# Weights and tokens in loading order, and coefficients that land in the mixing blocks

## The chip, the cores and the metric

The kernel runs on one core of a Trainium2 chip. The metric is the device time of one execution in microseconds (us), as the median of several runs.

## The reference

The program is two transformer-like layers on `x` of shape (8, 32, 64, 128). The change acts in the first mixer, a spherical-harmonic convolution, together with the load of `x`. Cut to that part, it is:

```python
x_ft = _sht(x)                     # layer-normed x; real FFT over 128, Legendre sum over 64: [b, i, l, m]
top = jnp.einsum('bixy,ioxy->boxy', x_ft[:, :, :32, :32], w1)    # complex, i = o = 32, b = 8
bot = jnp.einsum('bixy,ioxy->boxy', x_ft[:, :, -32:, :32], w2)
out_ft[:, :, :32, :32] = top
out_ft[:, :, 32:, :32] = bot
x = x + _isht(out_ft)
```

Behind it come a token rule on 16-wide one-hot fields, a spiking attention block and a mixture of eight experts. The diff does not touch those.

## The kernel before

The spectral mixer is a row of blocks with a barrier between them. The first (analysis) block loads `x` in eight batches, takes layer-norm statistics, transposes, does the Fourier and the Legendre product on TensorE and stores the coefficients to DRAM in four quarters, which ScalarE issues. The mixing block takes eight chunks of four degrees l. For each it loads coefficients with i on 32 partitions, builds a block with VectorE (lower degrees, `w1`) and ScalarE (upper degrees, `w2`) by copying the coefficients and adding their rotated rows (-imaginary, real), multiplies it with the weights in two halves of 16 matmuls, and takes each half out of PSUM and stores it. Weights for the first four chunks are loaded during analysis; those of each later chunk are loaded when the chunk four earlier has been mixed. The synthesis block then reads the mixed coefficients back. The order around the change is set by these stores and loads through DRAM and by the barriers.

Of the kernel before, what the change touches and what calls it, by code (L numbers as in the profile page):

```python
# [14 lines left out]
F32 = mybir.dt.float32  # L15
# [19 lines left out]
LW = 8  # L35
WS = 2
# [17 lines left out]
def spectral_tables():  # L54
# [20 lines left out]
    for i in range(2):  # L75
# [17 lines left out]
        "token_row": (np.arange(NTILES)[None, :] * P + np.arange(P)[:, None]).astype(np.int32),  # L93
# [11 lines left out]
def build(nc, t, out):  # L105

    with ExitStack() as ctx:
# [12 lines left out]
        x_view = t["x"].rearrange("b (hp ip) w c -> b (ip w) hp c", ip=2)  # L120
# [6 lines left out]
        mixed = spectral_conv(nc, t, sb, pb, sem, x_sb, ident, minus_half, x_view, routing, par_rows, s_par)  # L127
# [77 lines left out]
def spectral_conv(nc, t, sb, pb, sem, x_sb, ident, minus_half, x_view, routing, par_rows, s_par):  # L205

    spectral_w = [t["L0_conv_w1r"], t["L0_conv_w1i"], t["L0_conv_w2r"], t["L0_conv_w2i"]]


    coef = nc.dram_tensor("coefficients", [M // MQ, H, L, MQ * RB], F32, kind="Internal").ap()  # L210
# [3 lines left out]
    with ExitStack() as both:  # L214
        wc = sb("wc", [P, WS, O, LW, M], at=both)
        s_w = [sem(f"mix_weights_{k}") for k in range(WS)]
        s_wq = [sem(f"mix_weights_late_{k}") for k in range(WS * LW // LQ)]
        w_late = [w.rearrange("i o (k l) m -> k i o (l m)", l=LQ) for w in spectral_w]
        w_view = [w.rearrange("i o (k l) m -> k i o (l m)", l=LW) for w in spectral_w]

        def load_w(eng, chunk):
            slot = chunk % WS
            for g in range(4):
                eng.dma_start(wc[32 * g:32 * g + 32, slot].rearrange("i o l m -> i o (l m)"), w_view[g][chunk]).then_inc(s_w[slot], 16)


        def load_late(eng, n):
            k = n % (WS * LW // LQ)
            at = n * LQ % LW
            for g in range(4):  # L230
                eng.dma_start(wc[32 * g:32 * g + 32, k * LQ // LW, :, at:at + LQ, :].rearrange("i o l m -> i o (l m)"), w_late[g][n])\
                    .then_inc(s_wq[k], 16)

        with ExitStack() as a:
# [7 lines left out]
            token = sb("token", [P, NTILES], I32, at=a)  # L242
# [7 lines left out]
            s_token = sem("a_token_rows_loaded")  # L250
# [12 lines left out]

            with nc.Block() as block:
                @block.sync
                def _(sp):
                    sp.dma_start(ident[:, :], t["identity"]).then_inc(s_const, 16)
                    sp.dma_start(efwd[:, :], t["fourier_forward"]).then_inc(s_const, 16)
                    sp.dma_start(token[:, :], t["token_row"]).then_inc(s_token, 16)
                    for b in range(B):  # L270
                        if b >= 2:
                            sp.wait_ge(s_x[b % 2], 16 * (b // 2))
                        sp.dma_start(x_sb[:, b * HP:(b + 1) * HP, 0:C], x_view[b]).then_inc(s_x[b % 2], 16)
# [3 lines left out]
                    for n in range(WS):  # L277
                        load_w(sp, n)
                    for k in range(2):
                        sp.wait_ge(s_cw[k], 32)  # L280
# [34 lines left out]
                def _(pool):  # L315
# [6 lines left out]
                    pool.wait_ge(s_token, 16)  # L322
# [3 lines left out]
                    nc.gpsimd.memset(x_sb[:, :, ROW + 1], 0.0)  # L326
                    nc.gpsimd.tensor_copy(x_sb[:, :, ROW].bitcast(I32), token[:, :])
# [48 lines left out]
                def _(act):  # L376
# [10 lines left out]
                    def quarter(q):  # L387
                        if q < 2:
                            return c1[:, q]
                        done = f_sb[:, (q - 2) * MQ:(q - 1) * MQ].rearrange("p m q r b -> p (m q r b)")  # L390
                        return done.rearrange("p (ih m f) -> p ih m f", ih=HP, m=MQ)

                    for m2 in range(M // 2):
                        n = 2 * m2 // MQ
                        k = n % 2
                        act.wait_ge(s_leg, m2 + 1)
                        ml = 2 * m2 % MQ
                        nc.scalar.activation(quarter(n)[:, :, ml:ml + 2, :].rearrange("p ih m f -> p m ih f"),
                                             ps_l[:, m2 % 2].rearrange("p m (ih f) -> p m ih f", ih=HP), ACT.Copy)\
                            .then_inc(s_c1, 1)  # L400
                        if ml + 2 == MQ:
                            act.wait_ge(s_c1, m2 + 1)
                            act.dma_start(coef[2 * m2 // MQ].rearrange("(ih ip) l f -> (ip l) ih f", ip=2),
                                          quarter(n).rearrange("p ih m f -> p ih (m f)")).then_inc(s_cw[k], 16)


        with ExitStack() as a:
            coefc = sb("coefc", [P, 2, M // MQ, LQ, MQ, RB], at=a)
            sblk = sb("sblk", [P, 2, LQ, M, 2 * RB], at=a)
            mo = sb("mo", [P, 2, 2, LQ * M // 4, 16], at=a)  # L410
            ps_m = pb("ps_m", [P, 2, M // 2, P], at=a)
            s_cc = [sem("coefficients_loaded_0"), sem("coefficients_loaded_1")]
            s_zero = sem("m_blocks_zeroed")
            s_sd = sem("m_lower_blocks")
            s_sa = sem("m_upper_blocks")
# [12 lines left out]
            with nc.Block() as block:  # L428
                @block.sync
                def _(sp):  # L430
                    for n in range(WS * LW // LQ, NCH):
                        sp.wait_ge(s_mm, n - WS * LW // LQ + 1)
                        load_late(sp, n)
# [5 lines left out]
                def _(pool):  # L439
                    nc.gpsimd.memset(sblk[:, 1], 0.0).then_inc(s_zero, 1)  # L440

                @block.vector
                def _(dve):
                    nc.vector.memset(sblk[:, 0], 0.0).then_inc(s_zero, 1)
                    dve.wait_ge(s_zero, 2)

                    def blocks(n):
                        k = n % 2
# [21 lines left out]
                    blocks(0)  # L470
                    for n in range(NCH):
                        if n + 1 < NCH:
                            blocks(n + 1)
# [3 lines left out]
                def _(act):  # L477
                    def load_coef(n):
                        need(act, s_sd, 2 * (n - 1))
                        need(act, s_sa, 2 * (n - 1))  # L480
                        for half in range(2):
                            base = coef.rearrange("q i l f -> i q (l f)")
                            off = (half * L2 + n * LQ) * MQ * RB
                            act.dma_start(coefc[64 * half:64 * half + 32, n % 2].rearrange("i q l m f -> i q (l m f)"),
                                         base[:, :, off:off + LQ * MQ * RB]).then_inc(s_cc[n % 2], 16)

                    load_coef(0)
                    load_coef(1)
                    act.wait_ge(s_zero, 2)

                    def blocks(n):
                        k = n % 2
                        act.wait_ge(s_cc[k], n // 2 * 32 + 32)
                        need(act, s_mm, n - 1)
                        for l in range(LQ):
                            dst = sblk[64:128, k, l, :, RB:2 * RB].rearrange("p (q m) f -> p q m f", q=M // MQ)
                            src = coefc[64:96, k, :, l]
                            nc.scalar.activation(dst[0:32], src, ACT.Copy)
                            nc.scalar.activation(dst[32:64, :, :, 0:B], src[:, :, :, B:RB], ACT.Copy, scale=-1.0)
                            ins = nc.scalar.activation(dst[32:64, :, :, B:RB], src[:, :, :, 0:B], ACT.Copy)  # L500
                            if l % 2:
                                ins.then_inc(s_sa, 1)

                    def evacuated(n):
# [3 lines left out]
                        for j in range(4):  # L508
                            rows = slice(32 * j, 32 * j + 32)
                            ins = nc.scalar.activation(mo[rows, k, :, M // 2:M, :],  # L510
                                                       ps_m[rows, 1].rearrange("p t (o op j) -> p op t o j", op=2, j=4)[:, :, :, :, j],
# [3 lines left out]
                    blocks(0)  # L515
                    load_coef(2)
                    for n in range(NCH):
                        if n + 1 < NCH:
                            blocks(n + 1)
                        if n + 3 < NCH:  # L520
                            load_coef(n + 3)
# [1450 lines left out]
```

## Time and profile before

| what | value |
| --- | --- |
| median of 3 runs | 1293.12 us (1289.17 to 1298.66) |
| profiled execution, span of its instructions | 1289.1 us (run of 1289.17 us the nearest of the three) |
| TensorE busy | 991.3 us (77%) |
| VectorE busy | 857.2 us (66%) |
| ScalarE busy | 653.0 us (51%) |
| GpSimd busy | 562.6 us (44%) |
| DMA, whole span | 93.12 MB in 111892 packets, mean 72 GB/s |
| mean granted TensorE clock | 0.851 of full |

A busy time is a sum over instructions of one engine, and a share is of the whole span. These are averages over stages with different limits. The mixer takes about the first sixth of the span, and there the 16 DMA engines move between 154 and 263 GB/s in nearly every fortieth of the span, against 20 to 60 GB/s in most of the rest.

### The profile page before, as it was taken

How to read it: one execution, taken by the hardware profiler on the slowest of the kernel's cores; microseconds unless marked ns; L12 is line 12 of the kernel's file. 1: busy time of each engine (PE TensorE's matmuls, PEld its weight loads, DVE VectorE, ACT ScalarE, POOL GpSimd, SP SyncE). 2: the span in 40 equal slices, each digit the busy share in tenths (PEclk: the TensorE clock that was granted, in tenths of full speed). 3: DMA queues.
4: the chain of work that ended last, by engine and by line, in shares of the span. 5: the costliest groups of instructions: out<-in, count | busy, mean ns of one | idle time of the engine just before them, and what ended most of it. 6: DMA issues, size and time to landing. Idle time of an engine off the chain costs nothing. (4 is left out here: it accounts for less than half of the span.)

```text
span 1289.1 us, 23769 instructions
## 1 busy us (share of the span) xinstructions
PE 991.3 (77%) x6627; PEld 835.3 (65%) x6628; DVE 857.2 (66%) x2738; ACT 653.0 (51%) x1398; POOL 562.6 (44%) x730
## 2 busy tenths in 40 slices
PE   9948756876677676868676353099999999999997
PEld 7838744654455564656565243088888888888886
DVE  7707633666579898897984756066666666666665
ACT  3427732454858877686755332044444444444443
POOL 3410000121122565755664668535555555555553
PEclk9968977977878878777787555599999999999999
DMA  9997966940010010000000001101111111111110
GB/s 263 229 249 154 240 164 156 269 118 20 20 50 20 20 45 23 29 15 23 21 16 27 20 24 35 61 23 44 42 48 48 50 41 48 46 50 48 49 34 7
DMA packets 111892, 93.12 MB, mean 72 GB/s; under 512 B 7980, under 2 KB 100524, under 8 KB 111049
## 3 DMA queue, kind: packets, MB, share of 16 engines
q1 hardware_dynamic: 83753, 62.28, 20.5%
q0 software_dynamic: 9056, 17.33, 4.1%
q10 hardware_dynamic: 19008, 12.59, 3.7%
q8 instruction: 37, 0.61, 0.2%
q14 instruction: 38, 0.31, 0.1%
HBM read 55.61 MB, written 38.32 MB: 73 GB/s over the span
## 5 line engine op out<-in xcount | busy, mean ns | idle before, releaser
L1734 POOL DMA_INDIRECT out_dram<-res,index x155 | 155.1, 1000 | 215.9 <-DVE res L1800 188.1
L1843 ACT ACTIVATE sil<-ps_h 128x512 f32<-128x512 f32 x155 | 92.5, 597 | 253.1 <-PE ps_h L1895 253.1
L1765 DVE TENSOR_TENSOR act_rows<-ps_h,sil 128x512 f32<-128x512 f32 x155 | 107.2, 692 | 131.9 <-ACT sil L1843 131.9
L1914 PE MATMUL ps_y<-r_raw,aT 128*128 x1240 | 163.8, 275 | 0.0
L161 POOL DMA_INDIRECT slots<-x_sb,r_pos x128 | 131.1, 1025 | 51.2 <-issue 36.0
L1914 PEld LDWEIGHTS ps_y<-r_raw,aT 128*128 128x128 f32 x1240 | 150.7, 192 | 0.1
L1893 PE MATMUL ps_h<-r_raw,uTh 128*128 x310 | 136.5, 440 | 1.9 <-DVE uTl L1759 1.6
L1894 PE MATMUL ps_h<-r_raw,uTh 128*128 x310 | 123.6, 399 | 0.0
L1895 PE MATMUL ps_h<-r_raw,uTl 128*128 x310 | 121.9, 393 | 0.0
L1093 PE MATMUL ps_q<-wqkv,zT 128*128 128x256 f32 x256 | 114.8, 541 | 0.0
L1205 POOL TENSOR_TENSOR x_sb<-x_sb,sy 128x256 f32<-128x256 f32 x64 | 43.7, 683 | 137.0 <-ACT sy L1351 136.8
L1093 PE MATMUL ps_q<-zT,wqkv 128*128 128x128 f32 x256 | 73.2, 379 | 31.6 <-DVE ps_q L1061 17.6
L202 POOL TENSOR_TENSOR e_tmp<-e_tmp,minus_half 128x16 f32<-128x16 f32 x16 | 46.8, 2924 | 110.0 <-DVE e_tmp L186 109.9
L1329 ACT ACTIVATE sig_q<-ps_q,under_one 128x768 bf16<-128x768 f32 x64 | 57.4, 896 | 71.5 <-PE ps_q L1093 71.5
L1903 PE MATMUL ps_a<-ident,act_rows 128*128 128x128 f32 x620 | 92.8, 272 | 0.1
L1849 ACT ACTIVATE aT<-ps_a 128x512 f32<-128x512 f32 x155 | 91.8, 592 | 1.0 <-PE ps_a L1903 1.0
L1903 PEld LDWEIGHTS ps_a<-ident,act_rows 128*128 128x128 f32 x620 | 77.0, 140 | 21.4 <-DVE act_rows L1765 0.5
L1093 PEld LDWEIGHTS ps_q<-zT,wqkv 128*128 128x128 f32 x256 | 55.2, 267 | 52.4 <-ACT zT L1299 19.5
L535 PE MATMUL ps_m<-wc,sblk 128*128 128x128 f32 x512 | 66.1, 294 | 28.5 <-ACT sblk L500 13.6
L535 PEld LDWEIGHTS ps_m<-wc,sblk 128*128 128x128 f32 x512 | 64.4, 209 | 30.7 <-issue 22.2
L1061 DVE SCALAR_TENSOR_TENSOR ps_q<-sig_q,ps_q 128x768 f32<-128x768 bf16 x56 | 54.5, 974 | 35.2 <-ACT sig_q L1329 35.1
L1093 PE MATMUL ps_o<-spk,kvm 128*128 128x64 bf16 x256 | 21.0, 212 | 73.8 <-DVE ps_o L1080 72.8
(242 smaller groups left out, 2459.5 us busy)
## 6 DMA issues: line engine op xcount, KB each, us to landing
slots<-zero SPq DMA_DIRECT2D x4, 2652.0 KB, 23.6
pay<-slots SPq DMA_DIRECT2D x39, 272.0 KB, 2.8
coefc<-coefficients ACTq DMA_DIRECT2D x16, 256.0 KB, 6.3
mixed<-mo ACTq DMA_DIRECT2D x16, 256.0 KB, 8.8
gin<-mixed SPq DMA_DIRECT2D x16, 256.0 KB, 14.9
r_raw<-in_L_ffn_W SPq DMA_DIRECT2D x8, 508.0 KB
out_dram<-res,index POOLq DMA_INDIRECT x155, 2.2
pana<-in_legendre_analysis SPq DMA_DIRECT2D x1, 2048.0 KB, 12.3
```

The source lines that it names most:

```text
L161: nc.gpsimd.indirect_dma_start(slots, bass.IndirectOffsetOnAxis(at, 0), x_sb[:, tile, :], None).then_inc(self.s_sc, 16)
L535: ins = nc.tensor.matmul(ps_m[:, half, t, :], sblk[:, n % 2, l, m:m + 4].rearrange("p m f -> p (m f)"), wc[:, c % WS, :, n * LQ % LW + l, ...
L1093: return nc.tensor.matmul(out, lhs, rhs, start=first, stop=True, skip_group_check=True)
L1734: nc.gpsimd.indirect_dma_start(out_rows, bass.IndirectOffsetOnAxis(at, 0), res[:, m % RES, :], None, bounds_check=TOKENS - 1, oob_is_err=F ...
L1765: nc.vector.tensor_tensor(act_rows[:, k], ps_h[:, k, :, DFF:], sil[:, k], ALU.mult).then_inc(s_act, 1)
L1843: nc.scalar.activation(sil[:, k], ps_h[:, k, :, 0:DFF], ACT.Silu).then_inc(s_sil, 1)
L1849: nc.scalar.activation(aT[:, k, :], ps_a[:, :], ACT.Copy).then_inc(s_ac, 1)
L1893: nc.tensor.matmul(dst, hi, upper_w[:, :, col], start=True, stop=False)
L1894: nc.tensor.matmul(dst, hi, lower_w[:, :, col], start=False, stop=False)
L1895: ins = nc.tensor.matmul(dst, lo, upper_w[:, :, col], start=False, stop=True)
L1903: ins = nc.tensor.transpose(ps_a[:, h * P:(h + 1) * P], act_rows[:, k, h // 2, (h % 2) * P:(h % 2 + 1) * P], ident[:, :])
L1914: ins = nc.tensor.matmul(dst, aT[:, k, (2 * e + h) * P:(2 * e + h + 1) * P], raw[:, 4 + h, col], start=(h == 0), stop=(h == 1))
```

## The change

The host hands over two new arrays. `token_rows` holds `x` with its eight payload columns (the row number among them) in the order of the partitions, and `mixing_weights` holds the weights as eight chunks of [128 partitions, 16 KB in one piece]. Before, a weight load covered 32 partitions in pieces of 1 KB (of 512 B for the later chunks), four loads to a set. The order of the coefficient tensor in DRAM becomes [i, l, quarter of m, ...], so that a load writes its 32 rows straight into the block (`sblk`, now three slots); the engines write only the 32 rotated rows. In the matmul the weights become the stationary operand and the blocks the moving one, and the order of rows in `mixed` follows. All stores of coefficients and mixed results, and the coefficient loads, go from ScalarE's queue to SyncE's. The diff, cut to its core:

```diff
-LW = 8
-WS = 2
+WS = 4
+SB = 3
...
-    coef = nc.dram_tensor("coefficients", [M // MQ, H, L, MQ * RB], F32, kind="Internal").ap()
+def spectral_conv(nc, t, sb, pb, sem, x_sb, ident, minus_half, routing, par_rows, s_par):
+
+    coef = nc.dram_tensor("coefficients", [H, L, M // MQ, MQ * RB], F32, kind="Internal").ap()
 
     mixed = nc.dram_tensor("mixed", [2, L2, P, M // 4 * 16], F32, kind="Internal").ap()
 
     with ExitStack() as both:
-        wc = sb("wc", [P, WS, O, LW, M], at=both)
+        wc = sb("wc", [P, WS, LQ, M // 4, P], at=both)
         s_w = [sem(f"mix_weights_{k}") for k in range(WS)]
-        s_wq = [sem(f"mix_weights_late_{k}") for k in range(WS * LW // LQ)]
-        w_late = [w.rearrange("i o (k l) m -> k i o (l m)", l=LQ) for w in spectral_w]
-        w_view = [w.rearrange("i o (k l) m -> k i o (l m)", l=LW) for w in spectral_w]
-
-        def load_w(eng, chunk):
-            slot = chunk % WS
-            for g in range(4):
-                eng.dma_start(wc[32 * g:32 * g + 32, slot].rearrange("i o l m -> i o (l m)"), w_view[g][chunk]).then_inc(s_w[slot], 16)
-
-
-        def load_late(eng, n):
-            k = n % (WS * LW // LQ)
-            at = n * LQ % LW
-            for g in range(4):
-                eng.dma_start(wc[32 * g:32 * g + 32, k * LQ // LW, :, at:at + LQ, :].rearrange("i o l m -> i o (l m)"), w_late[g][n])\
-                    .then_inc(s_wq[k], 16)
+
+        def load_w(eng, n):
+
+            eng.dma_start(wc[:, n % WS].rearrange("p l m k -> p (l m k)"), t["mixing_weights"][n]).then_inc(s_w[n % WS], 16)
...
                     for b in range(B):
                         if b >= 2:
                             sp.wait_ge(s_x[b % 2], 16 * (b // 2))
-                        sp.dma_start(x_sb[:, b * HP:(b + 1) * HP, 0:C], x_view[b]).then_inc(s_x[b % 2], 16)
+                        sp.dma_start(x_sb[:, b * HP:(b + 1) * HP, :], t["token_rows"][b]).then_inc(s_x[b % 2], 16)
                     sp.dma_start(pana[:, :, :], t["legendre_analysis"].rearrange("p (m q) -> p m q", m=M)).then_inc(s_pana, 16)
                     for n, name in enumerate(("lin_b", "bn_g", "bn_b", "bn_m", "bn_v")):
                         sp.dma_start(par_rows[4 * n:4 * n + 4, :], t[f"L1_conv_{name}"]).then_inc(s_par, 16)
                     for n in range(WS):
                         load_w(sp, n)
+                    for q in range(M // MQ):
+                        sp.wait_ge(s_c1, (q + 1) * MQ // 2)
+                        sp.dma_start(coef.rearrange("(ih ip) l q f -> (ip l) q ih f", ip=2)[:, q],
+                                     quarter(q).rearrange("p ih m f -> p ih (m f)")).then_inc(s_cw[q % 2], 16)
                     for k in range(2):
                         sp.wait_ge(s_cw[k], 32)
...
-                        if ml + 2 == MQ:
-                            act.wait_ge(s_c1, m2 + 1)
-                            act.dma_start(coef[2 * m2 // MQ].rearrange("(ih ip) l f -> (ip l) ih f", ip=2),
-                                          quarter(n).rearrange("p ih m f -> p ih (m f)")).then_inc(s_cw[k], 16)
...
-            coefc = sb("coefc", [P, 2, M // MQ, LQ, MQ, RB], at=a)
-            sblk = sb("sblk", [P, 2, LQ, M, 2 * RB], at=a)
-            mo = sb("mo", [P, 2, 2, LQ * M // 4, 16], at=a)
+            sblk = sb("sblk", [P, SB, 2, LQ, M, RB], at=a)
+            mo = sb("mo", [P, 2, 2, LQ * M // 4, RB], at=a)
...
-                    for n in range(WS * LW // LQ, NCH):
-                        sp.wait_ge(s_mm, n - WS * LW // LQ + 1)
-                        load_late(sp, n)
+                    def load_coef(n):
+                        for half in range(2):
+                            sp.dma_start(sblk[64 * half:64 * half + H, n % SB, half].rearrange("i l m f -> i (l m f)"),
+                                         coef[:, half * L2 + n * LQ:half * L2 + (n + 1) * LQ].rearrange("i l q f -> i (l q f)"))\
+                                .then_inc(s_cc[n % SB], 16)
+
+                    for n in range(SB):
+                        load_coef(n)
+                    for n in range(NCH):
+                        if n + SB < NCH:
+                            sp.wait_ge(s_mm, n + 1)
+                            load_coef(n + SB)
+                        if n + WS < NCH:
+                            load_w(sp, n + WS)
+                        sp.wait_ge(s_ed, n + 1)
+                        sp.wait_ge(s_ea, n + 1)
+                        for half in range(2):
+                            sp.dma_start(mixed[half, n * LQ:(n + 1) * LQ].rearrange("l p f -> p l f"),
+                                         mo[:, n % 2, half].rearrange("p (l m) f -> p l (m f)", l=LQ)).then_inc(s_mw[n % 2], 16)
...
-                    def blocks(n):
-                        k = n % 2
-                        dve.wait_ge(s_cc[k], n // 2 * 32 + 32)
-                        need(dve, s_mm, n - 1)
-                        for l in range(LQ):
-                            dst = sblk[0:64, k, l, :, 0:RB].rearrange("p (q m) f -> p q m f", q=M // MQ)
-                            src = coefc[0:32, k, :, l]
-                            nc.vector.tensor_copy(dst[0:32], src)
-                            nc.vector.tensor_scalar(dst[32:64, :, :, 0:B], src[:, :, :, B:RB], -1.0, None, ALU.mult)
-                            ins = nc.vector.tensor_copy(dst[32:64, :, :, B:RB], src[:, :, :, 0:B])
-                            if l % 2:
-                                ins.then_inc(s_sd, 1)
+                    for k in range(SB):
+                        nc.vector.memset(sblk[0:64, k, 1], 0.0).then_inc(s_zero[k], 1)
+
+                    def rotated(n):
+                        dve.wait_ge(s_cc[n % SB], n // SB * 32 + 32)
+                        for l in range(0, LQ, 2):
+                            src, dst = sblk[0:32, n % SB, 0, l:l + 2], sblk[32:64, n % SB, 0, l:l + 2]
+                            nc.vector.tensor_scalar(dst[:, :, :, 0:B], src[:, :, :, B:RB], -1.0, None, ALU.mult)
+                            nc.vector.tensor_copy(dst[:, :, :, B:RB], src[:, :, :, 0:B]).then_inc(s_sd, 1)
...
-                                                        ps_m[rows, 0].rearrange("p t (o op j) -> p op t o j", op=2, j=4)[:, :, :, :, j])
+                                                        ps_m[rows, 0].rearrange("p t (h j f) -> p h t j f", h=2, j=4)[:, :, :, j])
...
+                    def rotated(n):
+                        act.wait_ge(s_cc[n % SB], n // SB * 32 + 32)
+                        for l in range(0, LQ, 2):
+                            src, dst = sblk[64:96, n % SB, 1, l:l + 2], sblk[96:128, n % SB, 1, l:l + 2]
+                            nc.scalar.activation(dst[:, :, :, 0:B], src[:, :, :, B:RB], ACT.Copy, scale=-1.0)
+                            nc.scalar.activation(dst[:, :, :, B:RB], src[:, :, :, 0:B], ACT.Copy).then_inc(s_sa, 1)
...
-                        act.wait_ge(s_ed, n + 1)
-                        act.wait_ge(s_ea, n + 1)
-                        for op in range(2):
-                            act.dma_start(mixed[op, n * LQ:(n + 1) * LQ].rearrange("l p f -> p l f"),
-                                         mo[:, n % 2, op].rearrange("p (l m) o -> p l (m o)", l=LQ)).then_inc(s_mw[n % 2], 16)
...
-                            l, m = half * 2 + t // (M // 4), t % (M // 4) * 4
-                            ins = nc.tensor.matmul(ps_m[:, half, t, :], sblk[:, n % 2, l, m:m + 4].rearrange("p m f -> p (m f)"),
-                                                   wc[:, c % WS, :, n * LQ % LW + l, m:m + 4], start=True, stop=True)
+                            l, m = half * 2 + t // (M // 4), t % (M // 4)
+                            ins = nc.tensor.matmul(ps_m[:, half, t, :], wc[:, n % WS, l, m, :],
+                                                   sblk[:, n % SB, :, l, 4 * m:4 * m + 4].rearrange("p h m f -> p h (m f)"),
+                                                   start=True, stop=True)
                         return ins
 
                     for n in range(NCH):
-                        if n < WS * LW // LQ:
-                            pe.wait_ge(s_w[n * LQ // LW], 64)
-                        else:
-                            pe.wait_ge(s_wq[n - WS * LW // LQ], 64)
+                        pe.wait_ge(s_w[n % WS], n // WS * 16 + 16)
+                        if n < SB:
+                            pe.wait_ge(s_zero[n], 2)
...
-    orders = routing.orders.rearrange("p b h r (m j) -> p m r (b h) j", j=4)
+    orders = routing.orders.rearrange("p b h r (m j) -> p m r b h j", j=4)
...
-                            src = mixed[op].rearrange("l (j h r) f -> j h l (r f)", j=4, h=2)[j, half]
+                            src = mixed[half].rearrange("l (j op o) f -> j op l (o f)", j=4, op=2)[j, op]
                             p0 = op * 64 + half * L2
-                            sp.dma_start(gin[p0:p0 + L2, j].rearrange("p r m o -> p (r m o)"), src).then_inc(s_gin[j], 16)
+                            sp.dma_start(gin[p0:p0 + L2, j].rearrange("p o m f -> p (o m f)"), src).then_inc(s_gin[j], 16)
...
+def laid_out(inputs):
+
+    rest = {name: np.asarray(a) for name, a in inputs.items()}
+    x = rest.pop("x").reshape(B, HP, P, C).transpose(0, 2, 1, 3)
+    rows = np.zeros((B, P, HP, XW), np.float32)
+    rows[..., 0:C] = x
+    rows[..., ROW].view(np.int32)[...] = np.arange(TOKENS, dtype=np.int32).reshape(B, HP, P).transpose(0, 2, 1)
+    w = np.stack([rest.pop(f"L0_conv_{name}") for name in ("w1r", "w1i", "w2r", "w2i")])
+    w = w.reshape(4 * H, O // 2, 2, NCH, LQ, M // 4, 4).transpose(3, 0, 4, 5, 6, 2, 1).reshape(NCH, P, LQ * M * O)
+    return {"token_rows": rows, "mixing_weights": w, **rest}
```

## Rows read from the trace of the kernel before

**Rows 1.** Windows view (from:to, length, busy per engine and instructions, granted clock, DMA share, GB/s).

```profile
28.00:40.00 12.00, 11.50 (x103) 11.02 (x103) 11.62 (x50) 5.84 (x9) 5.80 (x2) 1.00 0.99 314
40.00:58.00 18.00, 16.62 (x145) 15.77 (x144) 16.32 (x65) 8.12 (x13) 9.38 (x7) 1.00 1.14 192
...
80.00:93.00 13.00, 3.78 (x8) 2.52 (x8) 0.00 (x0) 2.28 (x4) 0.00 (x0) 0.56 0.95 278
...
110.00:140.00 30.00, 25.46 (x212) 24.98 (x211) 20.35 (x52) 23.15 (x48) 0.00 (x0) 0.94 1.12 221
```

**Rows 2.** Timeline: last coefficient store, first matmuls of mixing, one half chunk.

```profile
87.70 0.37 ACTq L403 DMA_DIRECT2D coefficients<-f_sb  x1
...
100.66 20.41 PE L535 MATMUL ps_m<-wc,sblk 128*128 128x128 f32 x160 [13.63 <-ACT sblk L500]
...
126.99 3.81 PE L535 MATMUL ps_m<-wc,sblk 128*128 128x128 f32 x32
```

**Rows 3.** Groups by line, window 90 to 250 us: the mixing matmuls, what their idle waited for.

```profile
L535 PE MATMUL ps_m<-wc,sblk 128*128 128x128 f32 x512 | 66.1, 294 | 28.5 <-ACT sblk L500 13.6 <-ACT mo L510 9.5 <-DMA wc<-in_L_conv_w2i 5.1
```

More of the change, by code:

```diff
@@ L92, in spectral_tables @@
         "pair_number": np.tile(np.arange(PAIRS), (P, 1)).astype(np.float32),
-        "token_row": (np.arange(NTILES)[None, :] * P + np.arange(P)[:, None]).astype(np.int32),
         "token_before": np.triu(np.ones((P, P)), 1).astype(np.float32),
@@ L119, in build @@
         minus_half = sb("minus_half", [P, 2 * HP])
-        x_view = t["x"].rearrange("b (hp ip) w c -> b (ip w) hp c", ip=2)
         slots = nc.dram_tensor("slots", [SLOT_TILES * P, XW], F32, kind="Internal").ap()
@@ L126, in build @@
         s_par = sem("norm_parameters_loaded")
-        mixed = spectral_conv(nc, t, sb, pb, sem, x_sb, ident, minus_half, x_view, routing, par_rows, s_par)
+        mixed = spectral_conv(nc, t, sb, pb, sem, x_sb, ident, minus_half, routing, par_rows, s_par)
         routing.allocate(sb)
@@ L202, in inverse_deviation @@
     return nc.gpsimd.tensor_tensor(tmp[:, 3, :], tmp[:, 2, :], minus_half[:, 0:tmp.shape[2]], ALU.pow)
-def spectral_conv(nc, t, sb, pb, sem, x_sb, ident, minus_half, x_view, routing, par_rows, s_par):
-    spectral_w = [t["L0_conv_w1r"], t["L0_conv_w1i"], t["L0_conv_w2r"], t["L0_conv_w2i"]]
-    coef = nc.dram_tensor("coefficients", [M // MQ, H, L, MQ * RB], F32, kind="Internal").ap()
+def spectral_conv(nc, t, sb, pb, sem, x_sb, ident, minus_half, routing, par_rows, s_par):
+    coef = nc.dram_tensor("coefficients", [H, L, M // MQ, MQ * RB], F32, kind="Internal").ap()
     mixed = nc.dram_tensor("mixed", [2, L2, P, M // 4 * 16], F32, kind="Internal").ap()
     with ExitStack() as both:
-        wc = sb("wc", [P, WS, O, LW, M], at=both)
+        wc = sb("wc", [P, WS, LQ, M // 4, P], at=both)
         s_w = [sem(f"mix_weights_{k}") for k in range(WS)]
-        s_wq = [sem(f"mix_weights_late_{k}") for k in range(WS * LW // LQ)]
-        w_late = [w.rearrange("i o (k l) m -> k i o (l m)", l=LQ) for w in spectral_w]
-        w_view = [w.rearrange("i o (k l) m -> k i o (l m)", l=LW) for w in spectral_w]
-        def load_w(eng, chunk):
-            slot = chunk % WS
-            for g in range(4):
-                eng.dma_start(wc[32 * g:32 * g + 32, slot].rearrange("i o l m -> i o (l m)"), w_view[g][chunk]).then_inc(s_w[slot], 16)
-        def load_late(eng, n):
-            k = n % (WS * LW // LQ)
-            at = n * LQ % LW
-            for g in range(4):
-                eng.dma_start(wc[32 * g:32 * g + 32, k * LQ // LW, :, at:at + LQ, :].rearrange("i o l m -> i o (l m)"), w_late[g][n])\
-                    .then_inc(s_wq[k], 16)
+        def load_w(eng, n):
+            eng.dma_start(wc[:, n % WS].rearrange("p l m k -> p (l m k)"), t["mixing_weights"][n]).then_inc(s_w[n % WS], 16)
         with ExitStack() as a:
@@ L241, in spectral_conv @@
             tmp = sb("tmp", [P, 2, 4, HP], at=a)
-            token = sb("token", [P, NTILES], I32, at=a)
             ps_t = pb("ps_t", [P, 2, G * P], at=a)
@@ L249, in spectral_conv @@
             s_pana = sem("a_legendre_loaded")
-            s_token = sem("a_token_rows_loaded")
             s_x = [sem("x_loaded_0"), sem("x_loaded_1")]
@@ L262, in spectral_conv, with quarter @@
             s_cw = [sem("coefficients_stored_0"), sem("coefficients_stored_1")]
+            def quarter(q):
+                if q < 2:
+                    return c1[:, q]
+                done = f_sb[:, (q - 2) * MQ:(q - 1) * MQ].rearrange("p m q r b -> p (m q r b)")
+                return done.rearrange("p (ih m f) -> p ih m f", ih=HP, m=MQ)
             with nc.Block() as block:
@@ L268, in _ @@
                     sp.dma_start(efwd[:, :], t["fourier_forward"]).then_inc(s_const, 16)
-                    sp.dma_start(token[:, :], t["token_row"]).then_inc(s_token, 16)
                     for b in range(B):
@@ L321, in _ @@
                             inverse_deviation(nc, tmp[:, k], minus_half).then_inc(s_rstd, 1)
-                    pool.wait_ge(s_token, 16)
                     nc.gpsimd.memset(routing.zero[:, :], 0.0).then_inc(routing.s_zero, 1)
@@ L325, in _ @@
                     nc.gpsimd.memset(routing.zero[:, ROW:ROW + 1].bitcast(I32), TOKENS).then_inc(routing.s_zero, 1)
-                    nc.gpsimd.memset(x_sb[:, :, ROW + 1], 0.0)
-                    nc.gpsimd.tensor_copy(x_sb[:, :, ROW].bitcast(I32), token[:, :])
                 @block.tensor
@@ L385, in _ @@
                                     .then_inc(s_yT, 1)
[L387 to L391, printed above, removed]
                     for m2 in range(M // 2):
                         n = 2 * m2 // MQ
-                        k = n % 2
                         act.wait_ge(s_leg, m2 + 1)
@@ L400, in _ @@
                             .then_inc(s_c1, 1)
-                        if ml + 2 == MQ:
-                            act.wait_ge(s_c1, m2 + 1)
-                            act.dma_start(coef[2 * m2 // MQ].rearrange("(ih ip) l f -> (ip l) ih f", ip=2),
-                                          quarter(n).rearrange("p ih m f -> p ih (m f)")).then_inc(s_cw[k], 16)
         with ExitStack() as a:
-            coefc = sb("coefc", [P, 2, M // MQ, LQ, MQ, RB], at=a)
-            sblk = sb("sblk", [P, 2, LQ, M, 2 * RB], at=a)
-            mo = sb("mo", [P, 2, 2, LQ * M // 4, 16], at=a)
+            sblk = sb("sblk", [P, SB, 2, LQ, M, RB], at=a)
+            mo = sb("mo", [P, 2, 2, LQ * M // 4, RB], at=a)
             ps_m = pb("ps_m", [P, 2, M // 2, P], at=a)
[L412 to L415, printed above, removed]
+            s_cc = [sem(f"coefficients_loaded_{k}") for k in range(SB)]
+            s_zero = [sem(f"m_blocks_zeroed_{k}") for k in range(SB)]
+            s_sd = sem("m_lower_blocks_rotated")
+            s_sa = sem("m_upper_blocks_rotated")
             s_mh = sem("m_first_degrees_mixed")
@@ L439, in _ @@
                 def _(pool):
-                    nc.gpsimd.memset(sblk[:, 1], 0.0).then_inc(s_zero, 1)
+                    for k in range(SB):
+                        nc.gpsimd.memset(sblk[64:128, k, 0], 0.0).then_inc(s_zero[k], 1)
                 @block.vector
                 def _(dve):
-                    nc.vector.memset(sblk[:, 0], 0.0).then_inc(s_zero, 1)
-                    dve.wait_ge(s_zero, 2)
-                    def blocks(n):
-                        k = n % 2
-                        dve.wait_ge(s_cc[k], n // 2 * 32 + 32)
-                        need(dve, s_mm, n - 1)
-                        for l in range(LQ):
-                            dst = sblk[0:64, k, l, :, 0:RB].rearrange("p (q m) f -> p q m f", q=M // MQ)
-                            src = coefc[0:32, k, :, l]
-                            nc.vector.tensor_copy(dst[0:32], src)
-                            nc.vector.tensor_scalar(dst[32:64, :, :, 0:B], src[:, :, :, B:RB], -1.0, None, ALU.mult)
-                            ins = nc.vector.tensor_copy(dst[32:64, :, :, B:RB], src[:, :, :, 0:B])
-                            if l % 2:
-                                ins.then_inc(s_sd, 1)
+                    for k in range(SB):
+                        nc.vector.memset(sblk[0:64, k, 1], 0.0).then_inc(s_zero[k], 1)
[5 more added lines that the diff above has]
+                            nc.vector.tensor_copy(dst[:, :, :, B:RB], src[:, :, :, 0:B]).then_inc(s_sd, 1)
                     def evacuated(n):
@@ L466, in evacuated @@
                             ins = nc.vector.tensor_copy(mo[rows, k, :, 0:M // 2, :],
-                                                        ps_m[rows, 0].rearrange("p t (o op j) -> p op t o j", op=2, j=4)[:, :, :, :, j])
+                                                        ps_m[rows, 0].rearrange("p t (h j f) -> p h t j f", h=2, j=4)[:, :, :, j])
                         ins.then_inc(s_ed, 1)
-                    blocks(0)
+                    rotated(0)
                     for n in range(NCH):
                         if n + 1 < NCH:
-                            blocks(n + 1)
+                            rotated(n + 1)
                         evacuated(n)
@@ L477, in _ @@
                 def _(act):
[L478 to L502, printed above, removed]
+                    def rotated(n):
[4 more added lines that the diff above has]
+                            nc.scalar.activation(dst[:, :, :, B:RB], src[:, :, :, 0:B], ACT.Copy).then_inc(s_sa, 1)
                     def evacuated(n):
@@ L510, in evacuated @@
                             ins = nc.scalar.activation(mo[rows, k, :, M // 2:M, :],
-                                                       ps_m[rows, 1].rearrange("p t (o op j) -> p op t o j", op=2, j=4)[:, :, :, :, j],
+                                                       ps_m[rows, 1].rearrange("p t (h j f) -> p h t j f", h=2, j=4)[:, :, :, j],
                                                        ACT.Copy)
                         ins.then_inc(s_ea, 1)
-                    blocks(0)
-                    load_coef(2)
+                    rotated(0)
                     for n in range(NCH):
                         if n + 1 < NCH:
-                            blocks(n + 1)
-                        if n + 3 < NCH:
-                            load_coef(n + 3)
+                            rotated(n + 1)
                         evacuated(n)
-                        act.wait_ge(s_ed, n + 1)
-                        act.wait_ge(s_ea, n + 1)
-                        for op in range(2):
-                            act.dma_start(mixed[op, n * LQ:(n + 1) * LQ].rearrange("l p f -> p l f"),
-                                         mo[:, n % 2, op].rearrange("p (l m) o -> p l (m o)", l=LQ)).then_inc(s_mw[n % 2], 16)
                 @block.tensor
@@ L531, in half_mixed @@
                     def half_mixed(n, half):
-                        c = n * LQ // LW
                         for t in range(M // 2):
-                            l, m = half * 2 + t // (M // 4), t % (M // 4) * 4
-                            ins = nc.tensor.matmul(ps_m[:, half, t, :], sblk[:, n % 2, l, m:m + 4].rearrange("p m f -> p (m f)"),
-                                                   wc[:, c % WS, :, n * LQ % LW + l, m:m + 4], start=True, stop=True)
+                            l, m = half * 2 + t // (M // 4), t % (M // 4)
+                            ins = nc.tensor.matmul(ps_m[:, half, t, :], wc[:, n % WS, l, m, :],
+                                                   sblk[:, n % SB, :, l, 4 * m:4 * m + 4].rearrange("p h m f -> p h (m f)"),
+                                                   start=True, stop=True)
                         return ins
                     for n in range(NCH):
-                        if n < WS * LW // LQ:
-                            pe.wait_ge(s_w[n * LQ // LW], 64)
-                        else:
-                            pe.wait_ge(s_wq[n - WS * LW // LQ], 64)
+                        pe.wait_ge(s_w[n % WS], n // WS * 16 + 16)
+                        if n < SB:
+                            pe.wait_ge(s_zero[n], 2)
                         pe.wait_ge(s_sd, 2 * n + 1)
@@ L571, in synthesis_and_weights @@
     einv = sb("einv", [P, 2 * C], at=keep)
-    orders = routing.orders.rearrange("p b h r (m j) -> p m r (b h) j", j=4)
+    orders = routing.orders.rearrange("p b h r (m j) -> p m r b h j", j=4)
     with ExitStack() as a:
         psyn = sb("psyn", [P, M, P], at=a)
-        gin = sb("gin", [P, 4, RB, M // 4, 16], at=a)
+        gin = sb("gin", [P, 4, 16, M // 4, RB], at=a)
         ps_g = pb("ps_g", [P, 2, 2, 256], at=a)
@@ L602, in evacuate @@
             j, at = n2 // 4, n2 % 4
-            return copy(orders[:, 2 * at:2 * at + 2, :, :, j],
-                        ps_g[:, n2 % 2].rearrange("p m (r bh) -> p m r bh", r=2))
+            return copy(orders[:, 2 * at:2 * at + 2, :, :, :, j],
+                        ps_g[:, n2 % 2].rearrange("p m (h r b) -> p m r b h", h=HP, r=2))
         with nc.Block() as block:
@@ L1963 @@
     arrays, tensors = {}, {}
-    for name, a in {**inputs, **_CONSTANTS}.items():
+    for name, a in {**laid_out(inputs), **_CONSTANTS}.items():
         a = np.ascontiguousarray(a)
```

## The prediction

> Where the change acts, transfers bound the kernel first and ScalarE and transfers later. From 28 to 40 us, with x and the Legendre table coming in as full 128-partition loads, 314 GB/s moved; from 40 to 58 us, with 32-partition weight loads, 192 [rows 1].
>
> First gain: x and the table are in by about 40 us, as VectorE, not x, paces the analysis (11.62 of 12 us busy) [rows 1]. The 8.4 MB of early weights at 314 GB/s need 27 us, to 67 us; the 4.2 MB of coefficient stores at 278 GB/s another 15, to 82. Before, the last store was issued at 87.70 and the first matmul came at 100.66 [rows 2]. I estimate that the first matmul comes near 90, 10 us sooner.
>
> Second gain: mixing lasted 66.1 us of matmuls plus about 15 of waits behind its start (28.5 less 13.6), mostly for ScalarE's evacuation and late weights [rows 3]. ScalarE loses the plain copies and the issues, so eight chunks at twice 3.81 us, 61 us, would be TensorE's floor [rows 2]. But 3.15 MB per chunk (weights, coefficients, results) take 10 us at 314 GB/s, and results now queue behind weights, so four chunks go at transfer pace: about 68 us instead of 81, 13 us sooner. Synthesis and all behind it should only move up; x, the payload and the new evacuation order give about nothing.
>
> Sum: 10 + 13 = 23, hence 1270 us.
>
> It would end slower if strided coefficient stores ran at half of 278 GB/s (15 us lost) and chunks at 192 GB/s with results stuck behind weights (16.4 us each for four, 11 lost), against the 10 gained at the start: about 1309 us.
>
> Predicted 1270 us, range 1257 to 1285; chances: faster by over 1% 0.80, within 1% 0.15, slower by over 1% 0.05.

## The result and the profile after

The changed kernel takes 1269.25 us (median of 4 runs, 1266.47 to 1274.17) against 1292.75 us before (4 runs). The ratio is 0.9837, with a 95% interval of 0.981 to 0.9864: about 1.6% faster. The profiled execution took 1266.47 us, with a span of 1264.6 us (before 1289.1).

The windows view of the kernel after, over stretches that answer to [rows 1]:

```profile
28.00:40.00 12.00, 11.50 (x103) 11.02 (x102) 11.64 (x49) 5.84 (x9) 5.80 (x2) 1.00 1.01 431
40.00:58.00 18.00, 16.88 (x148) 16.02 (x147) 16.07 (x61) 8.12 (x13) 8.96 (x5) 1.00 0.66 279
...
52.00:54.00 2.00, 1.75 (x16) 1.51 (x15) 1.86 (x10) 1.08 (x2) 0.59 (x1) 1.00 0.04 16
...
58.00:68.00 10.00, 9.16 (x41) 6.97 (x41) 0.69 (x1) 5.37 (x9) 0.00 (x0) 1.00 0.36 104
...
110.00:140.00 30.00, 24.08 (x209) 23.43 (x209) 15.77 (x30) 14.73 (x27) 0.00 (x0) 1.00 0.97 330
```

The weights now come at up to 431 GB/s. From 52 to 54 us the DMA share is down to 0.04: the weights are in some 10 us before the first coefficients are ready to be stored. In the mixing stretch, 330 GB/s move instead of 221. The timeline of the kernel after, SyncE's queue, VectorE and TensorE, answers to [rows 2]:

```profile
63.28 4.00 SPq L267 DMA_DIRECT2D coefficients<-c  x2
70.55 3.99 SPq L267 DMA_DIRECT2D coefficients<-f_sb  x2
80.03 18.01 SPq L408 DMA_DIRECT2D sblk<-coefficients  x8
...
87.59 23.94 PE L493 MATMUL ps_m<-sblk,wc 128*128 128x128 f32 x192 [14.07 <-DVE sblk L444]
110.92 2.79 DVE L452 COPY mo<-ps_m 32x512 f32<-32x512 f32 x4 [5.82 <-DMA mixed<-mo]
139.60 14.53 PE L493 MATMUL ps_m<-sblk,wc 128*128 128x128 f32 x128 [1.13 <-DVE mo L452]
```

The first store is issued at 63.28 us, and the stores have landed when the first coefficients are asked for at 80.03. Part of what follows is new work: VectorE first clears its share of three blocks, and goes on to its rotated rows without a pause only at 86.59, while ScalarE could start on its own at 84.42 (VectorE's timeline, then ScalarE's).

```profile
84.79 1.76 DVE L437 MEMSET sblk<- 64x2048 f32 x1 [0.38 <-issue]
86.59 0.42 DVE L443 TENSOR_SCALAR sblk<-sblk 32x512 f32<-32x512 f32 x1
...
84.42 0.62 ACT L468 ACTIVATE sblk<-sblk 32x512 f32<-32x512 f32 x1 [10.26 <-DMA sblk<-coefficients]
```

By the difference of the two starts, the clearing holds the first matmul back by some 2 us (an estimate). That matmul comes at 87.59 (100.66 before), the last ends at 139.60 + 14.53 = 154.13. Before, it ended at 181.57, so mixing took 80.9 us and takes 66.5 now. The groups of this stretch (70 to 232 us; busy us, mean ns, then idle before and what ended it) answer to [rows 3]:

```profile
L493 PE MATMUL ps_m<-sblk,wc 128*128 128x128 f32 x512 | 60.6, 282 | 20.0 <-DVE sblk L444 14.1 <-DVE mo L452 5.9
...
L452 DVE COPY mo<-ps_m 32x512 f32<-32x512 f32 x32 | 22.0, 687 | 33.3 <-DMA mixed<-mo 18.9 <-PE ps_m L493 14.2
L477 ACT ACTIVATE mo<-ps_m 32x512 f32<-32x512 f32 x32 | 18.8, 588 | 36.5 <-PE ps_m L493 36.3
```

TensorE's waits behind the start of mixing fall from 14.9 us to 5.9. What is left comes through VectorE, which waits 18.9 us for stores of results to land. ScalarE waits for TensorE. The other 5.5 us of the gain are the matmuls themselves, 66.1 us busy before and 60.6 now. From 93 to 110 us, first before, then after:

```profile
93.00:110.00 17.00, 9.34 (x63) 9.37 (x64) 13.42 (x29) 10.73 (x24) 3.51 (x1) 0.63 0.38 94
```

```profile
93.00:110.00 17.00, 17.00 (x154) 17.00 (x154) 8.34 (x16) 8.84 (x16) 0.00 (x0) 1.00 0.71 222
```

TensorE was busy for 9.34 of these 17 us at a mean granted clock of 0.63, and is now busy for all of them at 1.00. From 110 to 140 us the clock was 0.94 and is 1.00.

Behind synthesis, SyncE issues the clearing of the slots of a later stage (first before, then after):

```profile
228.68 30.68 SPq L1369 DMA_DIRECT2D slots<-zero  x4
```

```profile
199.56 28.94 SPq L1327 DMA_DIRECT2D slots<-zero  x4
```

The lead over the kernel before is 13.1 us at the first matmul, 27.4 at the last and 29.1 at this point, but 24.5 at the end. The other 4.6 us are lost in the attention stage, whose instructions are the same in both. Two windows of its last part, with 446 matmul records each, first before, then after:

```profile
640.00:720.00 80.00, 54.66 (x446) 43.71 (x446) 54.97 (x182) 42.10 (x95) 46.83 (x61) 0.83 0.07 23
```

```profile
610.00:695.00 85.00, 63.45 (x446) 50.28 (x446) 53.44 (x180) 41.89 (x93) 45.56 (x57) 0.74 0.06 22
```

The granted clock is a mean of its two levels (1.2 and 2.4 GHz); it is 0.83 in one and 0.74 in the other, where the same number of matmuls stretches over 5 us more. The column "tail" of the table below gives the time from the clearing of the slots to the end of the span for every kernel.

### The profile page after: what moved, and what is told of

It reads as the page before. It is cut to its first block and busy times, and to the rows that moved or that the text cites. A ratio compares the mean times of both kernels' runs of the same rounds, so it can differ in the third digit from the quotient of the medians.

```text
span 1264.6 us, 23599 instructions
## 1 busy us (share of the span) xinstructions
PE 983.9 (78%) x6627; PEld 827.6 (65%) x6628; DVE 841.6 (67%) x2676; ACT 627.2 (50%) x1334; POOL 562.9 (45%) x730
## 5 line engine op out<-in xcount | busy, mean ns | idle before, releaser
L1287 ACT ACTIVATE sig_q<-ps_q,under_one 128x768 bf16<-128x768 f32 x64 | 57.3, 896 | 74.3 <-PE ps_q L1051 74.3
L1682 POOL TENSOR_SCALAR u_rows<-pay 128x127 f32<-128x127 f32 x156 | 73.0, 476 | 7.6 <-DMA pay<-slots 6.4
L493 PE MATMUL ps_m<-sblk,wc 128*128 128x128 f32 x512 | 60.6, 282 | 20.0 <-DVE sblk L444 14.1
```

What stands on the lines that cost most here:

```text
L1682: nc.gpsimd.tensor_scalar(u[:, m, q * P:(q + 1) * P - 1], pay[:, m, q, 0:C - 1], pay[:, m, q, SCALE:SCALE + 1], pay[:, m, q, SHIFT:SHIFT + ...
```

## The experiments

Each run undoes one part of the change, or two. Mixing is the time from the start of its first matmul to the end of its last. The tail is the time from the clearing of the slots to the end of the span. These three are from one trace of each kernel. The ratio is to the kernel before, run on the same chip. No run undoes the swap of the operands or the token rows.

| kernel | first matmul, us | mixing, us | tail, us | median, us | ratio (95%) |
| --- | --- | --- | --- | --- | --- |
| before | 100.66 | 80.9 | 1060.4 | 1292.75 | |
| changed | 87.59 | 66.5 | 1065.0 | 1269.25 | 0.9837 (0.981 to 0.9864) |
| weights back: 32 partitions, short pieces | 96.10 | 91.0 | 1066.2 | 1301.07 | 1.0069 (1.0044 to 1.0095) |
| weights over 32 partitions, whole pieces | 92.32 | 84.8 | 1065.8 | 1290.56 (one run) | |
| weights over 128 partitions, short pieces | 87.36 | 74.3 | 1065.3 | 1276.52 | 0.9891 (0.9849 to 0.9933) |
| stores back to ScalarE | 87.55 | 85.3 | 1065.5 | 1286.01 | 0.9945 (0.9909 to 0.9981) |
| the same, weights in short pieces | 87.16 | 74.6 | 1065.6 | 1274.85 | 0.9889 (0.9852 to 0.9927) |
| plain copies back | 86.28 | 65.8 | 1060.7 | 1260.36 | 0.9749 (0.9703 to 0.9795) |

### The weights back in 32-partition loads of short pieces

```diff
-            eng.dma_start(wc[:, n % WS].rearrange("p l m k -> p (l m k)"), t["mixing_weights"][n]).then_inc(s_w[n % WS], 16)
+            pieces = (t["early_weights"] if n < WS else t["late_weights"])[:, :, n % WS, :]
+            rows = wc[:, n % WS].rearrange("p l m k -> p (l m k)").rearrange("p (c e) -> p c e", e=256 if n < WS else 128)
+            for g in range(4):
+                eng.dma_start(rows[32 * g:32 * g + 32], pieces[32 * g:32 * g + 32]).then_inc(s_w[n % WS], 16)
...
```

> The changed kernel, but with each chunk of weights loaded as before: four loads of 32 partitions, in pieces of 1 KB (512 B for the last four chunks). Theory A (the weight loads set the gain): early weights at the 192 GB/s of before need 44 us from about 34 us on, the coefficient stores queue behind them, so the first matmul of mixing falls back from 87.6 us to 97 to 103, and mixing lengthens from 66.5 us to 75 to 85; the whole 1285 to 1300 us. Theory B (relief of ScalarE from issues and copies sets the gain): first matmul before 91 us, mixing under 70 us, the whole at most 1276 us.

Its windows and groups (70 to 232 us):

```profile
40.00:58.00 18.00, 17.24 (x151) 16.38 (x150) 16.08 (x62) 8.12 (x13) 8.96 (x5) 1.00 1.14 197
58.00:68.00 10.00, 8.81 (x39) 6.84 (x40) 1.02 (x1) 5.18 (x9) 0.00 (x0) 1.00 1.14 197
...
110.00:140.00 30.00, 18.92 (x150) 18.56 (x149) 9.44 (x19) 11.05 (x20) 0.00 (x0) 0.89 1.18 213
```

```profile
L496 PE MATMUL ps_m<-sblk,wc 128*128 128x128 f32 x512 | 68.4, 304 | 44.9 <-DVE mo L455 22.6 <-DVE sblk L447 22.2
...
L455 DVE COPY mo<-ps_m 32x512 f32<-32x512 f32 x32 | 22.0, 687 | 57.7 <-DMA mixed<-mo 41.5 <-PE ps_m L496 15.9
```

The weights run at 197 GB/s again, still fill the queue when coefficients are ready, and then hold back the stores of results that stand behind them: VectorE waits 41.5 us for those. Theory B falls: with every other part of the change in place the kernel is slower than before. The first matmul, 0.9 us ahead of theory A's range, and mixing, 6 us beyond it, say that the weights cost less ahead of mixing and more within it than I put; the whole is 1 us beyond its range. The matmuls, with their operands swapped as in the changed kernel, take 68.4 us at a granted clock of 0.89 from 110 to 140 us, so the swap alone doesn't shorten them. Between this first matmul and that of before lie 4.6 us, which the other parts of the change bring while the weights are slow. One of them shows in the windows, first here, then in the kernel before:

```profile
32.00:34.00 2.00, 2.00 (x20) 2.00 (x20) 2.00 (x12) 1.13 (x2) 0.20 (x1) 1.00 1.13 173
```

```profile
38.00:40.00 2.00, 2.00 (x20) 2.00 (x19) 2.00 (x11) 0.60 (x1) 0.83 (x1) 1.00 1.10 164
```

With `x` as token rows the queue is down to the rate of these weight loads by 32 us, and only by 38 before. What each part brings these runs don't divide.

### Fewer partitions or shorter pieces

The first kernel loads whole 16 KB pieces in four loads of 32 partitions, the second short pieces in one load of 128.

```diff
+            for g in range(4):
+                eng.dma_start(wc[32 * g:32 * g + 32, n % WS].rearrange("p l m k -> p (l m k)"),
+                              t["mixing_weights"][n][32 * g:32 * g + 32]).then_inc(s_w[n % WS], 16)
...
```

> The changed kernel, but each chunk of weights comes in four loads of 32 partitions, still 16 KB in one piece per partition. If the number of partitions of a load made it slow, the early weights run near 192 GB/s and the first matmul comes at 95 us or later, as with short pieces. If the short pieces made it slow, the early weights move at 270 GB/s or more and the first matmul comes before 90 us.

```diff
...
+            eng.dma_start(rows, pieces).then_inc(s_w[n % WS], 16)
...
```

> The changed kernel, but each chunk of weights, still one load over 128 partitions, comes in pieces of 1 KB (512 B for the last four chunks) that lie apart in DRAM. With 32 partitions and short pieces the first matmul came at 96.1 us and mixing took 91.0 us; with 32 partitions and whole pieces, 92.3 and 84.8. Theory A (the 32 partitions of a load are the larger part): first matmul at 87 to 90 us, mixing 66 to 74 us, the whole 1265 to 1279 us. Theory B (the short pieces are the larger part): first matmul at 92 us or later, mixing 80 us or more, the whole 1285 us or more.

Windows of the first (32 partitions) with a line of SyncE's queue, then windows of the second (short pieces):

```profile
24.73 7.44 SPq L216 DMA_DIRECT2D wc<-in_mixing_weights  x16
...
40.00:58.00 18.00, 17.08 (x150) 16.23 (x148) 16.05 (x62) 8.12 (x13) 8.96 (x5) 1.00 1.00 213
```

```profile
40.00:54.00 14.00, 13.25 (x116) 12.54 (x116) 13.52 (x58) 6.93 (x11) 6.64 (x3) 1.00 1.09 348
40.00:58.00 18.00, 16.61 (x145) 15.76 (x144) 16.11 (x60) 8.12 (x13) 8.96 (x5) 1.00 0.98 312
```

With 32 partitions the rate is 213 GB/s in whole pieces and 197 in pieces of 1 KB; with 128 partitions it is 348 even in pieces of 1 KB (the 312 of the longer window counts time in which the weights are already in). The four loads in place of one are not held up by their issue: all sixteen are issued by 32.2 us, and the DMA share is 1.00 from 40 to 58. So the number of partitions is the larger part: it costs 4.7 us at the first matmul and 18.2 in mixing, the short pieces nothing and 7.8. As a whole the first kernel took 1290.56 us, but in one run only, the second 1276.52. Both expectations overstate how clean the split is: the first matmul with 32 partitions came at 92.32, between the two bounds, and mixing with short pieces took 74.3 us, just over theory A's range.

### The stores back on ScalarE

```diff
-                        sp.dma_start(coef.rearrange("(ih ip) l q f -> (ip l) q ih f", ip=2)[:, q],
+                            act.dma_start(coef.rearrange("(ih ip) l q f -> (ip l) q ih f", ip=2)[:, n],
...
-                            sp.dma_start(mixed[half, n * LQ:(n + 1) * LQ].rearrange("l p f -> p l f"),
+                            act.dma_start(mixed[half, n * LQ:(n + 1) * LQ].rearrange("l p f -> p l f"),
```

> The changed kernel, but with the stores of coefficients and of mixed results issued by ScalarE again. Theory A: the weights have landed before the stores begin, so no issue stalls ScalarE for long; first matmul at 87 to 91 us; mixed results no longer queue behind weights, so mixing takes 62 to 67 us; the whole 1262 to 1274 us. Theory B: the stalls of 5 us in two issues come back, the first matmul at 95 us or later and mixing over 70 us; the whole 1280 us or more.

Neither theory holds. The coefficient stores don't stall ScalarE and the first matmul comes at 87.55, as theory A has it; but mixing takes 85.3 us, and the whole, 1286.0 us, lies where theory B put it, for another reason. Its ten runs spread from 1273.3 to 1293.8 us; the trace is of one of 1286.4. Its timeline, ScalarE's queue and VectorE:

```profile
99.56 1.84 ACTq L487 DMA_DIRECT2D mixed<-mo  x2
106.70 8.75 ACTq L487 DMA_DIRECT2D mixed<-mo  x2
...
126.79 2.79 DVE L449 COPY mo<-ps_m 32x512 f32<-32x512 f32 x4 [21.89 <-DMA mixed<-mo]
```

The result of the first chunk, issued at 99.56, has its buffer free only at about 126 us, when the three chunks of weights that SyncE issued at 97.89, 105.16 and 112.18 are in; ScalarE itself stands for 8.75 us in the issue of the second result. The view of the DMA queues from 99 to 124 us (queue, packets, MB, share; then issues with KB each and median us to landing; q10 is ScalarE's):

```profile
q1 hardware_dynamic: 680, 7.58, 90.3%
q10 hardware_dynamic: 1412, 0.70, 10.7%
...
mixed<-mo ACTq DMA_DIRECT2D x4, 256.0 KB, 19.5
```

And from 111 to 123 us:

```profile
q1 hardware_dynamic: 333, 4.13, 95.4%
q10 hardware_dynamic: 332, 0.16, 6.1%
```

Each packet of the weights' queue is 11 KB on average (7.58 MB in 680), each of ScalarE's 0.5 KB (0.70 MB in 1412). Over these 25 us ScalarE's queue got 8% of the bytes; from 111 to 123 us the two queues moved the same number of packets, and ScalarE's got 0.16 of 4.29 MB. That made a new theory, and the next run tests it: the same kernel with weights in short pieces over 128 partitions, the edit of the run on short pieces added.

> The kernel with the stores issued by ScalarE again, which took 1286.0 us as its store of mixed results needed about 25 us to land beside three chunks of weights, now with those weights in short pieces (1 KB, then 512 B) over 128 partitions. Theory A (two queues take turns by packet, so 512 B packets of results starve beside 16 KB packets of weights): the packets are now alike, so results land in 10 us or less, no wait of VectorE for a store is above 8 us, mixing takes 66 to 76 us, the whole 1265 to 1281 us. Theory B (a second queue starves beside a deep one whatever the packets): a wait of 15 us or more stays, mixing 80 us or more, the whole 1282 us or more.

The same view, same window, and the group of VectorE's evacuation:

```profile
q1 hardware_dynamic: 8693, 5.40, 86.6%
q10 hardware_dynamic: 3168, 1.57, 22.4%
...
mixed<-mo ACTq DMA_DIRECT2D x8, 256.0 KB, 8.7
```

```profile
L451 DVE COPY mo<-ps_m 32x512 f32<-32x512 f32 x32 | 22.0, 687 | 16.4 <-PE ps_m L497 10.9 <-DMA mixed<-mo 5.0
```

With packets alike, results land in 8.7 us instead of 19.5, VectorE's waits for them fall from 29.2 us to 5.0, and mixing from 85.3 us to 74.6, although these weights alone move more slowly. It is not a second queue as such that starves, but short packets beside long ones. The Trainium skill ("DMA: Bandwidth & Descriptors", Queues, rings and completion order) says that each DMA engine takes turns between its queues packet by packet. The traces agree: 333 packets against 332 from 111 to 123 us, and bytes went where the packets were long (8% for ScalarE's queue from 99 to 124 us against 22% with short pieces).

### The plain copies back

Coefficients land in a staging buffer, and VectorE and ScalarE copy them into two-slot blocks and rotate them, as before; the stores stay on SyncE, whose order of loads changes with the staging buffer.

```diff
-                            sp.dma_start(sblk[64 * half:64 * half + H, n % SB, half].rearrange("i l m f -> i (l m f)"),
+                            sp.dma_start(coefc[64 * half:64 * half + H, n % SB].rearrange("i l m f -> i (l m f)"),
...
+                            nc.scalar.activation(own, src, ACT.Copy)
```

> The changed kernel, but with the coefficients landing in a staging buffer and copied into two-slot blocks by VectorE and ScalarE, as before; the output is the same. Theory A: ScalarE needs 5.5 us of block work and 2.4 us of evacuation per chunk, 7.9 us, against 8.3 us per chunk of the changed kernel's mixing, so mixing takes 66 to 70 us and the whole 1267 to 1275 us. Theory B: ScalarE sets the pace again, mixing takes 75 us or more, the whole 1278 us or more.

Its windows, then its mixing group (70 to 232 us):

```profile
110.00:140.00 30.00, 24.57 (x214) 24.12 (x215) 22.47 (x59) 27.90 (x59) 0.00 (x0) 1.00 0.88 310
```

```profile
L508 PE MATMUL ps_m<-sblk,wc 128*128 128x128 f32 x512 | 60.3, 281 | 19.4 <-ACT sblk L482 13.8 <-DVE mo L463 5.6
```

ScalarE is busy for 27.90 of 30 us instead of 14.73, and mixing takes 65.8 us, no longer than in the changed kernel. Landing in the blocks gave nothing in mixing. Mixing lies at the lower edge of theory A's range, but the whole, 1260.36 us, is 6.6 us below it. That this kernel is 9 us faster than the changed one is not the doing of mixing: it issues the clearing of the slots at 199.62 us, the changed kernel at 199.56.

```profile
199.62 28.79 SPq L1342 DMA_DIRECT2D slots<-zero  x4
...
610.00:695.00 85.00, 56.80 (x471) 45.29 (x470) 59.00 (x200) 44.55 (x99) 50.57 (x66) 0.82 0.07 22
```

From there to the end of the span it needs 1060.7 us and the kernel before 1060.4; the changed kernel needs 1065.0, and the five other kernels without the plain copies 1065.3 to 1066.2. So the loss in the tail goes with this part of the change in all eight traces, wherever the tail begins (199.6 to 233.1 us). From 610 to 695 us the granted clock is 0.82 here and 0.74 in the changed kernel, and more matmuls are done (471 records against 446). Over the 92 us that begin 408 us after the clearing, it is 0.80 in the two kernels with the plain copies and 0.74 in each of the six without. Why code of the mixer tells on a stage so far behind it, no run shows. The profiled spans differ by 4.3 us, all of it in the tail; what makes up the rest of the difference of the medians no trace shows.

## Why the prediction was right

The forecast was 1270 us, 23 us sooner; measured were 1269.25, 23.5 sooner. The main cause is the way in which the mixing weights are loaded: all 128 partitions in one load, in pieces of 16 KB. With only the weights put back into 32-partition loads of short pieces, the kernel took 1301.1 us, 31.8 more than the changed one and 0.7% more than before. The number of partitions is the larger part (18.2 us of mixing, against 7.8 for the short pieces, each undone alone): with 32 partitions and whole pieces the kernel took 1290.6 us (one run), with 128 partitions and short pieces 1276.5.

**Before mixing: right in kind, too small.** I reckoned that faster weights would let the coefficient stores through and bring the first matmul from 100.7 us to 90. It came at 87.6. The step that was mis-sized is the rate: I took 314 GB/s, the mean of a stretch of the kernel before (28 to 40 us), and set the weights' end at 67 us with 15 us of stores behind it. That mean mixes a slow start (179 GB/s from 28 to 30 us) and slow weight loads at its end (164 from 38 to 40) with the Legendre table, which comes as the new weights do, over 128 partitions in pieces of 16 KB, and at 442 GB/s:

```profile
28.00:30.00 2.00, 1.75 (x16) 1.51 (x16) 1.83 (x12) 0.92 (x2) 0.17 (x1) 1.00 0.72 179
...
34.00:36.00 2.00, 1.75 (x17) 1.51 (x15) 1.78 (x12) 1.85 (x3) 0.07 (x1) 1.00 1.04 442
```

The weights moved at up to 431 GB/s and were in by about 53 us, before the stores began at 63.3; from there on not they but the analysis set the time. They also began sooner than the 40 us that I took, by about 33 us (an estimate: 8.4 MB at 431 GB/s take 19.5 us). The stores then took 16.7 us, about the 15 of the forecast. So the term is 13.1 us instead of 10.

**Mixing: near the forecast, partly for a wrong reason.** I forecast 68 us instead of 81, with TensorE's floor at 61 and four chunks of weights paced by transfers at 10 us each, the results behind the weights in one queue. The sum was not right by its own terms: four chunks at 7.6 us and four at 10 make 70.5. Mixing took 66.5: TensorE was busy for 60.6 us (66.1 before) and waited 5.9 (14.9 before). The floor was met, and VectorE did wait 18.9 us for results to land, but that cost TensorE only 5.9. But I also counted on ScalarE losing the plain copies and the issues. With the copies put back alone, ScalarE was busy for 27.9 of 30 us and mixing took 65.8 us: the copies were worth nothing once the weights came fast. And the stores do matter, though not chiefly as work of ScalarE: with them issued by ScalarE again the kernel took 1286.0 us. A store of 0.5 KB packets on a queue of its own starved beside the 8 to 16 KB packets of weights and coefficients (the two queues moved 332 and 333 packets in 12 us, 0.16 MB against 4.13), and VectorE waited 29.2 us for results, once for 21.9. With those weights in short pieces the starving went away (1274.9 us). I took the common queue for a cost; it is what lets the long packets pay.

**Behind the mixer: wrong.** I held that everything behind it should only move up. The lead grew to 29.1 us by the end of synthesis, and then 4.6 us were lost in the attention stage, whose work is unchanged: its last part, of 446 matmul records, took 85 us at a mean granted clock of 0.74 instead of 80 us at 0.83. The stretch from the end of synthesis to the end of the program took 1060.4 us before and 1065.0 after. It took 1060.7 with the plain copies put back, and 1065.3 to 1066.2 in five other kernels that had other parts of the change undone but not this one. So the loss goes with letting the coefficients land in the blocks, in one trace of each kernel; by what way, and why the clock falls so, is open. With the copies put back the kernel took 1260.4 us as a whole, 8.9 less than the changed one, so this part of the change cost time. That the total was met within a microsecond is in part luck: the terms were 3.1, 1.4 and 1.7 us too small (before mixing, in mixing, in synthesis), and this loss made up for most of it.

**The other side.** Strided coefficient stores at half their rate would have made it slower. They took 16.7 us where 15 were forecast, so that did not arise. The other half, chunks at 192 GB/s with results stuck behind them, is what the old weight loads brought with everything else changed: 197 GB/s, and 91.0 us of mixing. Its price of 11 us doesn't come out of its own chunk times: four at 16.4 us and four at 7.6 make 96 us, 15 more than before; measured were 10 more.

## What to carry to other kernels

Let a large load cover all 128 partitions in one DMA before thinking about anything else: that alone was most of the gain here. When its pieces become long, look at what small stores run beside it on other queues, and put them behind it in the same queue, one chunk at a time, if something waits for them. Work taken off an engine is worth only what the stage waits for that engine after the other parts of the change, which undoing it alone shows; here the kernel with the plain copies put back was the fastest, at 1260.4 us.

## What the runs showed of the hardware

- A load's rate depends on how many partitions it covers: 213 GB/s with 32 partitions and 16 KB pieces, 348 with 128 partitions and 1 KB pieces, up to 431 with 128 partitions and 16 KB pieces. The Trainium skill ("DMA: Bandwidth & Descriptors", Rules for kernel authors) asks for 128 partitions and at least 1 MiB per DMA for the most bandwidth; the rates here agree (the loads over 128 partitions were of 2 MiB, those over 32 of 0.5 MiB).
- Two queues don't share the DMA engines by bytes. Beside packets of 11 KB on average, a queue of 0.5 KB packets got 8% of the bytes, and a 256 KB store took 19.5 us to land in the median; 8.7 us beside short packets. In one stretch of 12 us the two queues moved 333 and 332 packets.
- An unchanged stage can run 4 to 5 us longer behind a change elsewhere, at a lower mean granted clock (0.74 against 0.83), with the same instructions. It did so in the six kernels without the plain copies (1065.0 to 1066.2 us to the end) and not in the two with them (1060.4 and 1060.7).
